# Attention and fp8 layer on one core: eleven score units placed among sixteen projection groups

## The chip, the cores and the metric

The kernel runs on one core of one Trainium2 chip. The metric is device time in microseconds, the median of several executions. The engines of the core are TensorE (PE in the profile, its weight loads PEld), VectorE (DVE), ScalarE (ACT), GpSimd (POOL) and SyncE (SP, which here only issues DMAs).

## What is computed

```python
def _layernorm(x, axis=-1, eps=1e-05): ...
# attention: 16 heads of 32, causal, rmsnorm and rotary embedding on q and k
qkv = jnp.einsum('bnh,hm->bnm', x, w_qkv)
q = rmsnorm(q, q_gamma)
k = rmsnorm(k, k_gamma)
q = q * cos + rotate_half(q) * sin
k = k * cos + rotate_half(k) * sin
scores = jnp.einsum('bhqd,bhkd->bhqk', q, k) / np.sqrt(HD)
scores = jnp.where(mask[None, None, :, :], scores, NEG)
attn = jax.nn.softmax(scores, axis=-1)
out = jnp.einsum('bhqk,bhkd->bhqd', attn, v)
...
x = x + _L0_attn_ref(_layernorm(x, axis=-1), ...)       # x is (4, 512, 512)
x = x + _L0_ffn_ref(_layernorm(x, axis=-1), L0_ffn_weight)   # both operands through fp8 e4m3, blocks of 128
```

## The kernel before

There are four batches of 512 rows and, in each, four groups of four heads: sixteen steps, numbered s = 4b + hg. A batch is four tiles of 128 rows. Most products are made of three matmuls on operands split into a high and a low part.

Step s does three things at once. TensorE projects q, k and v of step s + 2 from the normalised input (`project`, L469); it transposes the normalised and rotated q and k of step s + 1 (`transpose_qk`, L485); and it makes the scores of step s (`scores`, L497). The scores are only there for their row maxima. VectorE takes these (`row_max`, L1378), TensorE transposes them (`transpose_max`, L514), ScalarE negates them (`shift_row`, L1145) and a DMA lays them as one more row under q. Only then are the scores made again in transposed form with the maxima subtracted (`t_scores`, L533), put through exp on ScalarE and multiplied by v (`attend`, L553).

The scores come in eleven units, u = 0 to 10 (S_UNITS, L39). Unit 0 is the first row tile of four heads, 128 columns each; units 1 and 2 are the second tile, two heads of 256 columns each; units 3 to 6 the third tile, one head of 384 columns each; units 7 to 10 the fourth, one head of 512 columns each. They use two PSUM banks in turn, so unit u may start only when the maxima of unit u - 2 are done: `pe.wait_ge(s_max, NS * s + u - 1)` counts the finished units.

In steps 3 to 13 (L985) TensorE's order is a loop of sixteen projection groups c = 0 to 15, three matmuls each, four groups to a row tile. Behind some groups stands a unit of scores, and SCORES_AT (L60) says behind which: the position of c in that tuple is the unit's number. `transpose_qk` stands behind group 4 and ahead of a unit in the same place, `transpose_max` behind group 14 (MAX_AT, L61). Then come the value and sum products of the step before, and then the phase with the transposed scores (`t_phase`), into which the output projection, the feed-forward part or the transposition of the next batch is laced. `step_start` (L435) waits at the head of each step for PSUM banks, among others for the sums that VectorE adds into x.

VectorE's order is also written by hand (L1530). It takes the maxima of units 0 to 5, then `qk_lo` (L1371), the low part of the transposed q and k of step s + 1, then the maxima of units 6 to 10. In steps 6, 7, 10, 11 and 13, called quantising steps below, the operations that quantise two row tiles to fp8 (`ffn_quant`, L1441) stand between the maxima; in the first of a batch's two (6, 10, 13) `ffn_shift` (L1438) stands behind the maxima of unit 0. Steps 3, 4, 5, 8, 9 and 12 have none of this and are called plain steps. After the maxima VectorE normalises the attention output of the step before (`normalise`, L1397 to L1406), which needs the products that TensorE makes behind the loop. Steps 0 to 2, 14 and 15 have their own order, which does not use SCORES_AT.

Of the kernel before, what the change touches and what calls it, by code (L numbers as in the profile page):

```python
# [56 lines left out]
WFFN_DONE = {3: 2, 5: 3, 6: 4}  # L57
FIRST_STEPS = 3

SCORES_AT = (0, 1, 2, 4, 5, 6, 7, 9, 10, 11, 12)  # L60
MAX_AT = 14  # L61


# [19 lines left out]
def build_program(nc, x, w_qkv, w_out, q_gamma, k_gamma, w_ffn, rope, out):  # L83
    with ExitStack() as ctx:
# [330 lines left out]
        def _(pe):  # L415
# [69 lines left out]
            def transpose_qk(s):  # L485

                pe.wait_ge(s_rope, steps_done(s))
                if s == 1:
                    pe.wait_ge(s_qk_lo, 2)
                if not (isinstance(s, int) and s < 2):  # L490
                    pe.wait_ge(s_exp, NST * (s - 1))
                for i in range(2):
                    for t in range(TT):
                        mm = pe.transpose(tp[i][:, t * P:(t + 1) * P], rot[:, t, i * P:(i + 1) * P], ident[:])  # L494
                    mm.then_inc(s_qkT, 1)

            def scores(s, hg, u):  # L497
                t, heads = S_UNITS[u]
                if u == 0:
                    pe.wait_ge(s_stack, 16 * STACKS * (s + 1))  # L500
                if not (isinstance(s, int) and s == 0 and u < 2):
                    pe.wait_ge(s_max, NS * s + u - 1)
                bank = sp_[(NS * hg + u) % 2]
                q_st, k_st = q_stack[0:SPLIT_ROWS, hg % 2], k_stack[0:SPLIT_ROWS, hg % 2]
                width = (t + 1) * P

                for i, j in enumerate(heads):
                    lo = i * width
                    mm = pe.matmul(bank[:, lo:lo + width], q_st[:, j, t * P:(t + 1) * P],  # L509
                                   k_st[:, j, 0:width], start=(i == 0), stop=True,  # L510
                                   skip_group_check=True)
                mm.then_inc(s_S, 1)
# [461 lines left out]
            def body(b, first, last):  # L974
                for hg in range(FIRST_STEPS if first else 0, G):
# [9 lines left out]
                    for c in range(G * TT):  # L985
                        if more2:
                            project(s + 2, (hg + 2) % G, c // G, [c % G])
                        if c == G and more1:
                            transpose_qk(s + 1)
                        if c in SCORES_AT:  # L990
                            scores(s, hg, SCORES_AT.index(c))
                        if c == MAX_AT:
# [949 lines left out]
```

## Time and profile before

| | |
|---|---|
| median of 3 runs | 505.35 us (505.19 to 506.03) |
| the profiled execution | 507.57 us, of which the profile's span is 505.8 us |
| PE busy | 465.9 us (92%), 3268 matmuls |
| DVE busy | 396.7 us (78%) |
| POOL busy | 279.6 us (55%) |
| ACT busy | 228.0 us (45%) |

All times in the rows are microseconds from the start of the span. In a timeline, a row is a start, a duration and an instruction, and a bracket at its end is the idle time of the engine before it with what ended it. Matmuls are pipelined: the next one starts before the duration of the last is over, so the distance of two starts is what one costs.

### The profile page before, as it was taken

What the parts mean: (1) busy time and instruction counts of PE and PEld (TensorE: products, weight loads), DVE (VectorE), ACT (ScalarE), POOL (GpSimd) and SP (SyncE); (2) the same over time, 40 slices, a digit from 0 to 9 for tenths busy, and PEclk for the clock granted to TensorE, in tenths of its full rate; (3) what the DMA queues carried; (4) which work ended last, traced back from release to release, by engine and by line L of the source; (5) the groups of instructions that cost most, each with busy time, mean ns of one, the idle gap of its engine ahead of it and who ended that gap; (6) DMA issues with size and microseconds to landing.
All of it is one profiled execution on the core that took longest, in us unless ns stands there. A gap on an engine that the chain in (4) does not pass through costs nothing.

```text
span 505.8 us, 9106 instructions
## 1 busy us (share of the span) xinstructions
PE 465.9 (92%) x3268; PEld 345.5 (68%) x3268; DVE 396.7 (78%) x1029; ACT 228.0 (45%) x477; POOL 279.6 (55%) x197
## 2 busy tenths in 40 slices
PE   0998898999997999898999999898999989899997
PEld 0997666667674967566585968576686855558765
DVE  4899788876899668888886768878865788875783
ACT  2733366455536236353535445353534336254440
POOL 5277807592828083593928382684927268231362
PEclk9999999999999899999999999999999999999999
DMA  8806314423443130403473130403352040602002
GB/s 232 278 23 154 76 33 104 137 64 76 135 96 113 38 90 6 101 23 84 116 225 80 47 80 18 105 6 85 125 153 59 10 101 17 167 22 106 1 1 83
DMA packets 31901, 43.90 MB, mean 87 GB/s; under 512 B 7408, under 2 KB 12400, under 8 KB 31856
## 3 DMA queue, kind: packets, MB, share of 16 engines
q1 hardware_dynamic: 26048, 36.36, 26.7%
q10 hardware_dynamic: 5808, 6.95, 5.0%
q8 instruction: 26, 0.43, 0.4%
q14 instruction: 19, 0.16, 0.1%
HBM read 13.80 MB, written 4.19 MB: 36 GB/s over the span
## 4 chain that ended last, share of the span: by engine, by line
PE 62%; DVE 22%; POOL 5%; issue 4%; ACT 3%; DMA 2%; SPq 0%; ACTq 0%; POOLq 0%; DVEq 0%
PE sp L509 7%; PE pv L553 6%; PE gp L479 6%; PE tp L533 6%; DVE sp L1387 5%; PE dn L553 5%; PE gp L480 5%; PE gp L481 5%; PE tp L528 3%; PE tp L494 2%; ACT prob L1059 1%; DVE qkT_lo L1376 1%; DMA xh<-in_L_attn_x 1%; PE sp L568 1%; PE sp L572 1%
## 5 line engine op out<-in xcount | busy, mean ns | idle before, releaser
L1387 DVE CUSTOM_DVE_ANT_0 sp<-sp,mask_q 128x128 f32<-128x128 f32 (+3 forms) x256 | 121.4, 511 | 37.2 <-PE sp L509 35.7
L1059 ACT ACTIVATE prob<-tp 128x512 f32<-128x512 f32 x150 | 87.6, 600 | 60.7 <-PE tp L533 59.5
L479 PE MATMUL gp<-wqkv_hi,hT_hi 128*128 128x384 f32 x248 | 88.6, 357 | 5.1 <-DVE x L1461 3.0
L1793 POOL TENSOR_TENSOR ss<-ss,half_neg 128x32 f32<-128x32 f32 (+1 forms) x17 | 87.7, 5156 | 2.0 <-DVE ss L1630 1.7
L480 PE MATMUL gp<-wqkv_lo,hT_hi 128*128 128x384 f32 x248 | 84.7, 341 | 0.0
L481 PE MATMUL gp<-wqkv_hi,hT_lo 128*128 128x384 f32 x248 | 84.1, 339 | 0.0
L509 PE MATMUL sp<-k_stack,q_stack 96*128 96x128 f32 (+3 forms) x256 | 75.8, 352 | 8.1 <-DVE rowmax L1387 7.5
L1802 POOL TENSOR_TENSOR rot<-qk,rope_c 128x512 f32<-128x512 f32 x30 | 39.0, 1323 | 65.1 <-ACT qk L1034 61.2
L533 PE MATMUL tp<-q_stack,k_stack 97*128 97x384 f32 (+2 forms) x240 | 70.7, 361 | 0.0
L1034 ACT COPY qk<-gp 128x256 f32<-128x256 f32 x62 | 23.3, 375 | 87.6 <-PE gp L481 85.4
L509 PEld LDWEIGHTS sp<-k_stack,q_stack 96*128 96x128 f32 x256 | 44.7, 193 | 23.6 <-DVE rowmax L1387 21.8
L479 PEld LDWEIGHTS gp<-wqkv_hi,hT_hi 128*128 128x128 f32 x248 | 47.7, 193 | 14.5 <-issue 12.3
L480 PEld LDWEIGHTS gp<-wqkv_lo,hT_hi 128*128 128x128 f32 x248 | 47.8, 193 | 2.3
L481 PEld LDWEIGHTS gp<-wqkv_hi,hT_lo 128*128 128x128 f32 x248 | 47.3, 191 | 0.0
L333 POOL TENSOR_TENSOR tmp<-qk,rope_s 128x256 f32<-128x256 f32 x56 | 40.5, 755 | 6.6 <-DVE ss L1362 6.6
L528 PEld LDWEIGHTS tp<-ident_bf,mask_q 128*128 128x128 bf16 x150 | 14.4, 96 | 40.2 <-issue 21.7
L528 PE MATMUL tp<-ident_bf,mask_q 128*128 128x256 bf16 (+1 forms) x150 | 39.1, 261 | 2.9 <-ACT prob L1059 1.7
L553 PE MATMUL pv<-prob,v 128*32 128x512 f32 (+3 forms) x480 | 41.3, 439 | 0.0
L553 PE MATMUL dn<-prob,ones 128*32 128x512 f32 (+3 forms) x480 | 40.8, 435 | 0.0
L533 PEld LDWEIGHTS tp<-q_stack,k_stack 97*128 97x128 f32 x240 | 40.0, 197 | 0.1
L1387 DVE DVE_READ_ACCUMULATOR2_ANT rowmax<- 128x1 f32 x256 | 36.2, 141 | 0.1
L1810 POOL TENSOR_TENSOR rot<-rot,ss 128x1024 f32<-128x1024 f32 x15 | 28.9, 1923 | 3.0 <-DVE rot L1369 1.1
(253 smaller groups left out, 880.6 us busy)
## 6 DMA issues: line engine op xcount, KB each, us to landing
q_stack<-qkT_hi SPq DMA_DIRECT2D x128, 64.0 KB, 2.0
k_stack<-qkT_hi SPq DMA_DIRECT2D x100, 64.0 KB, 2.0
q_stack<-qkT_lo SPq DMA_DIRECT2D x64, 64.0 KB, 2.0
out<-x SPq DMA_DIRECT2D x16, 256.0 KB, 2.2
k_stack<-qkT_lo SPq DMA_DIRECT2D x48, 64.0 KB, 2.0
x<-in_L_attn_x SPq DMA_DIRECT2D x3, 1024.0 KB, 5.1
xh<-in_L_attn_x ACTq DMA_DIRECT2D x2, 1024.0 KB, 5.3
k_stack<-qkT_hi ACTq DMA_DIRECT2D x28, 64.0 KB, 2.1
```

The costliest lines, as they stand in the source:

```text
L333: eng.tensor_tensor(t4[:, :, i, :, h * HALF:(h + 1) * HALF], src, sin, ALU.mult).then_inc(s_sin, 1)
L479: pe.matmul(dst, a_hi[:, i, :], w_hi[:, i], start=(i == 0), stop=False)
L480: pe.matmul(dst, a_hi[:, i, :], w_lo[:, i], start=False, stop=False)
L481: mm = pe.matmul(dst, a_lo[:, i, :], w_hi[:, i], start=False, stop=(i == G - 1))
L509: mm = pe.matmul(bank[:, lo:lo + width], q_st[:, j, t * P:(t + 1) * P], k_st[:, j, 0:width], start=(i == 0), stop=True, skip_group_check=True)
L528: pe.matmul(bank[:].rearrange("p (a n) -> p a n", n=P)[:, 0:(n - 1) * step + 1:step, :], mask_q[:, N - P:N], ident_bf[:].unsqueeze(1).to_b ...
L533: mm = pe.matmul(bank[:, lo:lo + width], k_st[:, j, kt * P:(kt + 1) * P], q_st[:, j, kt * P:N], start=False, stop=True, skip_group_check=True)
L553: mm = pe.matmul(dst[c, kt * P:N], lhs, prob[:, u, lo:lo + N - kt * P], start=(kt == 0), stop=(last_chunk and n == len(by_kt) - 1), skip_g ...
L1059: act.activation(prob[:, v, :], tp[v % 2][:], ACT.Exp, scale=SM_SCALE).then_inc(s_exp, 1)
L1387: ins = dve.tensor_tensor_reduce(out=src, in0=src, in1=mask_q[:, N - w:N], scale=1.0, scalar=NEG, op0=ALU.add, op1=ALU.max, accum_out=m[:, ...
L1793: pool.tensor_tensor(dst, src, half_neg[:].to_broadcast([P, src.shape[-1]]), ALU.pow).then_inc(done, 1)
L1802: pool.tensor_tensor(r[:, :, i], raw[:, :, i], cos, ALU.mult).then_inc(s_cos, 1)
```

## The change

One tuple is different. Unit 3 goes from behind group 4, where it followed `transpose_qk`, to behind group 3. Units 4, 5 and 6 stay behind groups 5, 6 and 7. Units 7 to 10 go from behind groups 9 to 12 to behind groups 8 to 11. The maxima's transposition stays behind group 14. No instruction is added or removed on any engine, and the orders of the other engines are as before.

```diff
-SCORES_AT = (0, 1, 2, 4, 5, 6, 7, 9, 10, 11, 12)
+SCORES_AT = (0, 1, 2, 3, 5, 6, 7, 8, 9, 10, 11)
 MAX_AT = 14
```

## Rows read from the trace of the kernel before

**Rows 1.** The page: the chain by engine; score units' weight loads (count, busy, mean ns).

```profile
PE 62%; DVE 22%; POOL 5%; issue 4%; ACT 3%; DMA 2%; SPq 0%; ACTq 0%; POOLq 0%; DVEq 0%
...
L509 PEld LDWEIGHTS sp<-k_stack,q_stack 96*128 96x128 f32 x256 | 44.7, 193 | 23.6 <-DVE rowmax L1387 21.8
```

**Rows 2.** Waits of PE, 100 to 430 us: in total, times, longest.

```profile
PE sp L509 <- DVE rowmax L1387: 5.2, 14, 0.6
```

**Rows 3.** Timeline of PE in step 8, a plain step: start, duration, instruction.

```profile
251.69 0.41 PE L479 MATMUL gp<-wqkv_hi,hT_hi 128*128 128x384 f32 x1
...
254.16 0.51 PE L509 MATMUL sp<-k_stack,q_stack 96*128 96x256 f32 x2
...
255.04 0.34 PE L479 MATMUL gp<-wqkv_hi,hT_hi 128*128 128x384 f32 x1
...
257.15 0.35 PE L509 MATMUL sp<-k_stack,q_stack 96*128 96x384 f32 x1
...
259.79 0.40 PE L509 MATMUL sp<-k_stack,q_stack 96*128 96x512 f32 x1
260.03 0.34 PE L479 MATMUL gp<-wqkv_hi,hT_hi 128*128 128x384 f32 x1
...
260.58 0.49 PE L509 MATMUL sp<-k_stack,q_stack 96*128 96x512 f32 x1
260.91 0.34 PE L479 MATMUL gp<-wqkv_hi,hT_hi 128*128 128x384 f32 x1
...
263.50 0.27 PE L516 MATMUL sp<-ident,rowmax 128*16 128x128 f32 x1
```

**Rows 4.** Timeline of DVE in step 8.

```profile
254.73 0.14 DVE L1387 DVE_READ_ACCUMULATOR2_ANT rowmax<- 128x1 f32 x1
...
258.71 1.28 DVE L1376 TENSOR_TENSOR qkT_lo<-tp,qkT_hi 128x512 fp32r<-128x512 f32 x2
...
260.38 0.14 DVE L1387 DVE_READ_ACCUMULATOR2_ANT rowmax<- 128x1 f32 x1
...
267.10 0.72 DVE L1397 STREAM_TRANSPOSE att<-dn 128x512 f32<-128x512 f32 x1 [0.69 <-PE dn L553]
```

**Rows 5.** Timeline of PE in step 7, a quantising step: units 8, 10, maxima.

```profile
233.05 0.50 PE L509 MATMUL sp<-k_stack,q_stack 96*128 96x512 f32 x1 [0.57 <-DVE rowmax L1387]
...
235.20 0.50 PE L509 MATMUL sp<-k_stack,q_stack 96*128 96x512 f32 x1 [0.18 <-DVE rowmax L1387]
...
237.42 0.28 PE L516 MATMUL sp<-ident,rowmax 128*16 128x128 f32 x1 [0.67 <-DVE rowmax L1387]
```

**Rows 6.** Timeline of DVE in step 7: maxima of units 3 and 4.

```profile
228.57 0.57 DVE L1387 CUSTOM_DVE_ANT_0 sp<-sp,mask_q 128x384 f32<-128x384 f32 x1 [0.60 <-PE sp L509]
...
229.28 0.57 DVE L1387 CUSTOM_DVE_ANT_0 sp<-sp,mask_q 128x384 f32<-128x384 f32 x1
```

**Rows 7.** Timeline of PE and, below, DVE in step 6.

```profile
197.62 0.50 PE L509 MATMUL sp<-k_stack,q_stack 96*128 96x256 f32 x2
...
198.76 0.14 DVE L1387 DVE_READ_ACCUMULATOR2_ANT rowmax<- 128x1 f32 x1
...
201.00 0.57 DVE L1387 CUSTOM_DVE_ANT_0 sp<-sp,mask_q 128x384 f32<-128x384 f32 x1
```

**Rows 8.** Timeline of PE and, below, DVE in step 10.

```profile
310.15 0.50 PE L509 MATMUL sp<-k_stack,q_stack 96*128 96x256 f32 x2 [0.20 <-DVE rowmax L1387]
...
310.91 0.14 DVE L1387 DVE_READ_ACCUMULATOR2_ANT rowmax<- 128x1 f32 x1
```

**Rows 9.** Timeline of PE at the head of step 5: groups 0 and 4.

```profile
163.71 0.66 PE L479 MATMUL gp<-wqkv_hi,hT_hi 128*128 128x384 f32 x1 [2.99 <-DVE x L1461]
...
169.39 0.34 PE L479 MATMUL gp<-wqkv_hi,hT_hi 128*128 128x384 f32 x1
```

**Rows 10.** Windows: length, busy us of PE, PEld, DVE, ACT, POOL, then PEclk, DMA.

```profile
164.00:166.00 2.00, 2.00 (x9) 2.00 (x9) 0.39 (x2) 0.00 (x0) 1.08 (x1) 0.50 0.00 0
400.00:412.00 12.00, 10.58 (x62) 8.55 (x64) 11.57 (x34) 3.91 (x11) 2.56 (x2) 1.00 0.33 78
```

## The prediction, made before the changed kernel was run

> **What bounds the kernel now.** I read the page's chain first: most of it is TensorE, a fifth VectorE [rows 1]. So in most stretches every added wait of TensorE is added time, and in the rest it is VectorE that must not be held up. The list of TensorE's waits says where the two meet: in the middle of the kernel its commonest waits are those of a score unit for row maxima, 14 times and 5.2 us in all [rows 2]. The timelines of a plain and a quantising step then tell the two kinds of step apart.
>
> In plain step 8 TensorE runs through without a bracket. But unit 8, at 260.58, starts right behind the maxima of unit 6, which end at 260.38 + 0.14 = 260.52 [rows 3, 4]. It met its wait with nothing to spare, and its cost shows that: unit 7 takes 260.03 - 259.79 = 0.24, unit 8 takes 260.91 - 260.58 = 0.33 [rows 3]. In quantising step 7 TensorE waits at unit 8 (0.57), at unit 10 (0.18) and at the maxima's transposition (0.67) [rows 5], while VectorE works from the maxima of unit 4 on, at 229.28, with no bracket any more [rows 6]. There VectorE is the bound and TensorE has 1.4 us to give away.
>
> **One group moves to the other side of a wait.** A group costs 260.58 - 260.03 = 0.55 on the clock of step 8, of which 0.02 is the wait at its end; I take 0.53 [rows 3]. Before, unit 8 has groups 0 to 9 plus 10 ahead of it; now it has one group less. Its wait is the same. VectorE's order has `qk_lo` in front of the maxima of unit 6, and that block, 258.71 to 259.99, follows unit 5, which doesn't move [rows 4]. So VectorE can't be sooner.
>
> Plain steps: after the change TensorE comes to unit 8 at about 260.03, waits until about 260.58, and then still owes group 10. Unit 9 has group 10 ahead of it as it had group 11, unit 10 likewise, so these keep their distances; and between unit 10 and the maxima's transposition lie three groups in place of two. The transposition goes from 263.50 to 264.03, all behind it by as much. That is 0.53 in each of six plain steps, 3.2 us. No plain step has room on TensorE to take it in.
>
> Is it given back later? The next work of VectorE, the normalisation, waits for TensorE's products (0.69 idle) [rows 4], so it moves with them. The 2.99 wait at the head of step 5 is for VectorE's sum into x [rows 9]; that chain starts with such a normalisation, so it moves as well, and the losses of steps 3 and 4 pass through it.
>
> Quantising steps: TensorE comes to unit 8 one group sooner and waits 0.57 + 0.53 = 1.1 in place of 0.57 for the same maxima. Group 10 is then made behind unit 8, where group 11 was. Behind unit 10 (235.20) come its own 0.33, as unit 8's in step 8, and three groups, 1.59, which ends at 237.12; the maxima's transposition can't start before 237.42 [rows 5]. So the extra group fits into the 0.67 wait with 0.3 left. Cost nothing, as long as that cover holds; if it were gone it would be 0.53 a step here too.
>
> **Unit 3 ahead of the keys' transposition.** The same work lies ahead of unit 4 as before (groups up to 5, the transposition, unit 3), so unit 4 would stay at 257.15. What is new is unit 3's own wait: it needs the maxima of unit 1. In step 8 these end at 254.73 + 0.14 = 254.87, and unit 3 would start at 255.04 [rows 3, 4]. That is 0.17 ahead, less than the 0.19 that a load of its weights takes [rows 1], so a part of the load is laid bare. Bounds: nothing, and the 0.09 by which unit 8 is dearer than unit 7 [rows 3]. I take 0.06, since the lead is nearly the load. It holds up unit 4 and with it VectorE's chain to unit 8, so it is lost in plain and quantising steps alike: five plain steps (in step 5 the early groups run at the low clock and the lead is long) and steps 7, 11 and 13, which have leads of 0.18 or less: 8 x 0.06 = 0.5 us.
>
> In step 6 it is more. There `ffn_shift` waits for GpSimd and the maxima of unit 1 end at 198.76 + 0.14 = 198.90. Unit 2 starts at 197.62; from unit 2 over group 3 it is 255.04 - 254.16 = 0.88 in step 8 [rows 3], so unit 3 would start at 198.50 [rows 7]. It waits to 198.96 and has its load bare: 0.55 in all. Unit 4 then comes 0.55 later, at about 201.15, and its maxima, now at 201.00 [rows 7], at about 201.5. VectorE is the chain from there, so 0.5 us is lost. In step 10 unit 3's time would be 310.15 + 0.88 = 311.03 and the maxima end at 311.05 [rows 8]: wait and bare load, some 0.17.
>
> VectorE gets the maxima of unit 3 done sooner, and that brings nothing: the next ones need unit 4. The transposition of q and k is some 0.25 later, and so are the copy and the DMAs that fill the stacks of step s + 1. Their users are the low part at 258.71 [rows 4], which waits for the maxima of unit 5 anyway, and the next step. I cost this at nothing; if the copy were late, its 0.25 would be paid at unit 8. SyncE's and GpSimd's orders are as they were.
>
> **The sum.** 3.2 + 0.5 + 0.5 + 0.2 = 4.4 us. The profiled execution took 507.57, so it would take 512.0; the median of the runs stands 2.2 lower, at 505.35, and the forecast on it is 509.8. The lower bounds of the terms (no bare loads, step 6 taken in) give 3.2; the upper ones (0.09 in nine steps, 0.6 in step 6, and 0.3 in step 10) give 4.9.
>
> One term has a larger spread. After the 2.99 wait of step 5 the clock was at 0.50 [rows 10], that is 1.2 GHz. From group 0 to group 4 step 5 takes 169.39 - 163.71 = 5.68 us against 255.04 - 251.69 = 3.35 us in step 8: 2.3 us [rows 3, 9]. All this lies 1.2 us later after the change, and where the clock falls and rises need not move with it. So 2.3 less, if it doesn't fall, or as an estimate 1 more.
>
> **Rivals.** First, slower by the clock. In quantising step 13 the three waits add up to 1.4 us and the clock is 1.00 over the whole step [rows 10]; now 1.1 us of it is in one piece, ahead of unit 8. If that makes the clock fall as in step 5, it costs up to 2.3 us each time: one fall gives 512.1, five give 521. For it speaks that a wait did bring the low clock in step 5; against it that 1.1 us is far from 2.99, and that the total in the step is hardly changed.
>
> The Trainium skill has a rule beside this row ("TensorE: Matmul & The Clock Gate", section "A second HAM failure mode: psum-queue depth-cycling"): short idle spells between groups of matmuls, repeated often, can make the clock swing between its two levels. By that rule the 521 above would be the outcome; the trace of before, with three such spells a step at a clock of 1.00, does not bear it out so far.
>
> Second, no change: the losses are taken in by later waits. It needs VectorE's work that ends the waits of later steps not to hang on TensorE's products. The 2.99 at step 5 would swallow the 1.2 of steps 3 and 4, and the maxima's wait in the quantising steps (0.3 left in each) 1.5 more. That leaves 1.7, and with the clock of step 5 gained nothing: 505.3 to 507. Against it speaks the bracket at the normalisation [rows 4].
>
> Third, faster. The place is VectorE between the maxima of units 3 and 4 in quantising steps. It idled 0.60 ahead of the maxima of unit 3 in step 7 [rows 6]; if its chain were set by that and not by unit 4, it would start up to 0.6 sooner there and in steps 10, 11 and 13, together at most 2.4 us (step 6 has no such gap), and with the losses of the plain steps taken in: 503.0 or a little more. The point where it decides is whether unit 4 is there by then. In step 7 its maxima start at 229.28 [rows 6], after unit 4 and not after VectorE's own work, so I hardly believe it.
>
> That the change doesn't do what it says is ruled out by its form: the positions rise, and every unit is still issued once.
>
> **Chances.** The forecast 0.81, with its own range 507.3 to 511.0, and up to 512.2 with a clock that falls once more or stays low longer; the clock rival 0.06; no change 0.08; faster 0.05. The range 507.2 to 512.2 leaves out the last two and the dearer half of the clock rival. About 0.2% (1.0 us) is what a measurement of this kernel can tell from no change: faster than 504.3 has 0.05, within has 0.08, slower 0.87.
>
> **What would show it.** In step 8's timeline: a bracket of about 0.55 at unit 8, behind row maxima, and 0.33 to the next group; three groups between unit 10 and the maxima's transposition, which lies 0.6 later counted from group 0. In steps 7 and 11: about 1.1 at unit 8, 0.18 at unit 10, and 0.1 to 0.3 at the maxima's transposition, at a distance from group 0 that grew by less than 0.1. In step 6: a bracket of 0.4 to 0.5 at unit 3. The wait for maxima at score units grows by 3 us in plain and by 2.7 us in quantising steps. It is wrong if unit 8 in the plain steps starts without a wait, if the clock is low in a step where it was not, or if the maxima's transposition in a quantising step has no wait left.

## The result, and the profile after

The changed kernel takes 511.29 us (median of 4 runs, 510.16 to 512.77), beside 505.69 us for the kernel before on the same chip. The ratio is 1.0089, with a 95% interval of 1.0057 to 1.012: it is slower. This ratio and those below are not quotients of the medians; that quotient is 1.0111 here, inside the same interval. On the median of 505.35 that stands ahead of the prediction the ratio gives 509.9 us, and the interval 508.2 to 511.4. The profiled execution took 512.77 us with a span of 511.0 us, 5.2 us more than before. Of these, 1.0 us lies ahead of step 3, where both kernels have the same instructions in the same order (unit 0 of step 3 at 111.52 in place of 110.49). It arises before the first scores, which start anywhere from 46.34 to 48.34 us in the traces of this document; why is open.

The page after has the same busy times within 1% and a little more VectorE in its chain. The second line is the group of the score units on TensorE: count, busy, mean ns, and then the idle time in front, with what ended most of it. The third is that of their weight loads.

```profile
PE 60%; DVE 24%; issue 5%; POOL 5%; ACT 3%; DMA 2%; SPq 0%; ACTq 0%; POOLq 0%; DVEq 0%
...
L509 PE MATMUL sp<-k_stack,q_stack 96*128 96x128 f32 (+3 forms) x256 | 75.7, 351 | 12.8 <-DVE rowmax L1387 12.3
...
L509 PEld LDWEIGHTS sp<-k_stack,q_stack 96*128 96x128 f32 x256 | 44.8, 194 | 31.0 <-DVE rowmax L1387 28.9
```

TensorE's waits from 100 to 435 us are summed up in one row. Those at score units were 5.2 us in 14 pieces [rows 2] and are now:

```profile
PE sp L509 <- DVE rowmax L1387: 9.9, 21, 1.0
```

Step 8, plain, on TensorE; it answers to [rows 3]. The rows are units 2, 3, the transposition of q and k, units 4, 7, 8, and the maxima's transposition:

```profile
257.33 0.50 PE L509 MATMUL sp<-k_stack,q_stack 96*128 96x256 f32 x2
...
258.20 0.34 PE L509 MATMUL sp<-k_stack,q_stack 96*128 96x384 f32 x1
...
258.91 1.03 PE L494 MATMUL tp<-ident,rot 128*128 128x128 f32 x8
...
260.31 0.34 PE L509 MATMUL sp<-k_stack,q_stack 96*128 96x384 f32 x1
...
262.42 0.40 PE L509 MATMUL sp<-k_stack,q_stack 96*128 96x512 f32 x1
...
263.74 0.51 PE L509 MATMUL sp<-k_stack,q_stack 96*128 96x512 f32 x1 [0.40 <-DVE rowmax L1387]
...
267.20 0.27 PE L516 MATMUL sp<-ident,rowmax 128*16 128x128 f32 x1
```

Unit 7 to unit 8 was 260.58 - 259.79 = 0.79 us with group 10 between them. Now it is 263.74 - 262.42 = 1.32 us with group 9 between them, 0.53 more. The reason stands on VectorE at the same place [rows 4]: the low part, and then the end of the maxima of unit 6 at 263.55 + 0.14 = 263.69, right ahead of unit 8:

```profile
261.87 1.28 DVE L1376 TENSOR_TENSOR qkT_lo<-tp,qkT_hi 128x512 fp32r<-128x512 f32 x2
263.07 0.56 DVE L1387 CUSTOM_DVE_ANT_0 sp<-sp,mask_q 128x384 f32<-128x384 f32 x1
263.55 0.14 DVE L1387 DVE_READ_ACCUMULATOR2_ANT rowmax<- 128x1 f32 x1
```

Step 7, quantising, on TensorE, as [rows 5]: units 8 and 10, the last matmul ahead of the maxima's transposition and the transposition itself; below them, on VectorE, the end of the maxima of unit 10.

```profile
236.20 0.51 PE L509 MATMUL sp<-k_stack,q_stack 96*128 96x512 f32 x1 [0.98 <-DVE rowmax L1387]
...
238.35 0.50 PE L509 MATMUL sp<-k_stack,q_stack 96*128 96x512 f32 x1 [0.19 <-DVE rowmax L1387]
...
240.10 0.34 PE L481 MATMUL gp<-wqkv_hi,hT_lo 128*128 128x384 f32 x1
240.58 0.28 PE L516 MATMUL sp<-ident,rowmax 128*16 128x128 f32 x1
...
240.39 0.14 DVE L1387 DVE_READ_ACCUMULATOR2_ANT rowmax<- 128x1 f32 x1
```

The wait of 0.57 has become 0.98, and that of 0.67 has gone from the row. The transposition is still set by VectorE: it starts 0.05 us after the maxima of unit 10, which end at 240.39 + 0.14 = 240.53. The added group fills most of the time up to it. What is left doesn't show as a bracket, since the end of a matmul is modelled, but in the distance of the two starts, 240.58 - 240.10 = 0.48 us, where one matmul of a group costs about 0.18: 0.3 us.

The distance from the start of unit 0 to the maxima's transposition tells for each step what happened between them. It is worked out from the timeline of TensorE of each profiled execution (step 8 before: 263.50 - 252.29 = 11.21):

| step | 3 | 4 | 5 | 6 | 7 | 8 | 9 | 10 | 11 | 12 | 13 |
|---|---|---|---|---|---|---|---|---|---|---|---|
| kind | plain | plain | plain | quant | quant | plain | plain | quant | quant | plain | quant |
| before | 11.20 | 11.86 | 13.04 | 13.40 | 13.37 | 11.21 | 11.20 | 13.57 | 13.37 | 11.19 | 13.36 |
| after | 11.73 | 12.42 | 13.58 | 13.89 | 13.36 | 11.73 | 11.75 | 13.80 | 13.36 | 11.73 | 13.38 |
| difference | 0.53 | 0.56 | 0.54 | 0.49 | -0.01 | 0.52 | 0.55 | 0.23 | -0.01 | 0.54 | 0.02 |

The plain steps sum to 3.24 us, the quantising ones to 0.72, all to 3.96. In step 5 the first groups ran at the low clock in both traces, for the same time: unit 4 stands 6.68 us behind unit 0 before and 6.69 after. Between the loops little changed: step 11 waits 0.82 us in place of 0.52 for the DMA of the maxima.

### The profile page after: what moved, and what is told of

Its sections match the earlier page's. It is cut to its first block, busy times and chain, and to the rows that moved or that the text cites. A ratio compares the mean times of both kernels' runs of the same rounds, so it can differ in the third digit from the quotient of the medians.

```text
span 511.0 us, 9106 instructions
## 1 busy us (share of the span) xinstructions
PE 468.6 (92%) x3268; PEld 346.1 (68%) x3268; DVE 397.0 (78%) x1029; ACT 227.7 (45%) x477; POOL 279.4 (55%) x197
## 3 DMA queue, kind: packets, MB, share of 16 engines
HBM read 13.80 MB, written 4.19 MB: 35 GB/s over the span
## 4 chain that ended last, share of the span: by engine, by line
PE 60%; DVE 24%; issue 5%; POOL 5%; ACT 3%; DMA 2%; SPq 0%; ACTq 0%; POOLq 0%; DVEq 0%
PE sp L509 6%; PE pv L553 6%; PE tp L533 6%; DVE sp L1387 6%; PE gp L479 5%; PE dn L553 5%; PE gp L480 5%; PE gp L481 5%; PE tp L528 3%; DVE qkT_lo L1376 3%; PE tp L494 2%; ACT prob L1059 1%; DMA xh<-in_L_attn_x 1%; PE sp L568 1%; PE sp L572 1%
## 5 line engine op out<-in xcount | busy, mean ns | idle before, releaser
L479 PE MATMUL gp<-wqkv_hi,hT_hi 128*128 128x384 f32 x248 | 89.9, 363 | 5.1 <-DVE x L1461 3.0
L1362 DVE TENSOR_REDUCE ss<-tmp 128x32 f32<-128x1024 f32 x15 | 18.2, 1215 | 16.4 <-ACT tmp L1039 16.4
```

What stands on the lines that cost most here:

```text
L479: pe.matmul(dst, a_hi[:, i, :], w_hi[:, i], start=(i == 0), stop=False)
```

## Experiments

### Unit 3 alone, and units 7 to 10 alone

```diff
-SCORES_AT = (0, 1, 2, 4, 5, 6, 7, 9, 10, 11, 12)
+SCORES_AT = (0, 1, 2, 3, 5, 6, 7, 9, 10, 11, 12)    # first kernel
+SCORES_AT = (0, 1, 2, 4, 5, 6, 7, 8, 9, 10, 11)     # second kernel
```

> The kernel before with unit 3 alone moved, from behind group 4 to behind group 3. My theory: the plain steps lose nothing, since group 10 still stands ahead of unit 8. Step 6 loses about 0.5 us and step 10 about 0.2 us, because unit 3 now waits for the maxima of unit 1; in all 0.7 us, ratio to before 1.001. The rival that the loss comes from unit 3 and from the later transposition of the keys expects most of the change's 4 us here (ratio 1.008).

> The kernel before with units 7 to 10 alone moved up by one group. My theory: a wait of 0.4 us ahead of unit 8 in each of the six plain steps and 0.53 us more from unit 0 to the maxima's transposition there, nothing in the five quantising steps, 3.2 us in all, ratio to before 1.006. The rival that unit 3 and the transposition carry the loss expects 0 to 0.5 us (1.000 to 1.001).

Unit 3 alone: ratio 1.0025 (1.0 to 1.0049), 508.69 us beside 507.99. Units 7 to 10 alone: 1.0055 (1.0031 to 1.0078), 510.17 us. The second is clear. The interval of the first reaches down to no change; its runs scatter by 3.4 us and can't resolve an effect of 0.7 us. The steps are sharper:

| step | 3 | 4 | 5 | 6 | 7 | 8 | 9 | 10 | 11 | 12 | 13 |
|---|---|---|---|---|---|---|---|---|---|---|---|
| unit 3 alone | 11.18 | 11.88 | 12.49 | 13.91 | 13.36 | 11.21 | 11.18 | 13.81 | 13.34 | 11.19 | 13.38 |
| units 7 to 10 alone | 11.74 | 12.39 | 12.99 | 13.37 | 13.37 | 11.74 | 11.74 | 13.58 | 13.37 | 11.74 | 13.34 |

The two halves don't overlap. Unit 3 costs 0.51 us in step 6 and 0.24 in step 10 and nothing in any other step, though it holds up the transposition of q and k everywhere. The last four units cost 0.53 to 0.55 us in steps 3, 4, 8, 9 and 12, and nothing in the quantising steps. Step 5 can't be read across executions, since its first groups ran at the low clock for unlike lengths (below).

### The new places in plain steps alone, and in quantising steps alone

```diff
+SCORES_OLD = (0, 1, 2, 4, 5, 6, 7, 9, 10, 11, 12)
+PLAIN = (3, 4, 5, 8, 9, 12)
+MOVE_PLAIN = True     # False in the second kernel
 ...
-                        if c in SCORES_AT:
-                            scores(s, hg, SCORES_AT.index(c))
+                        at = SCORES_AT if (s in PLAIN) == MOVE_PLAIN else SCORES_OLD
+                        if c in at:
+                            scores(s, hg, at.index(c))
```

> The new places in the plain steps 3, 4, 5, 8, 9 and 12 only, the old ones in the quantising steps. My theory: 3.2 us more than before, ratio 1.006. The rival that the longer waits of the quantising steps carry the loss expects under 1 us here.

> The new places in the quantising steps 6, 7, 10, 11 and 13 only. My theory: 0.7 us more than before, all of it in steps 6 and 10 (0.5 and 0.2); in steps 7, 11 and 13 the wait at unit 8 grows from 0.57 to about 1.0 us and the wait at the maxima's transposition shrinks from 0.67 to 0.2 us or less, with the distance from unit 0 to it unchanged. The rival expects 3 us or more here (ratio 1.006).

Plain alone: ratio 1.0056 (1.0034 to 1.0079). Quantising alone: 0.9995 (0.9968 to 1.0022), which can't be told from no change; the expected 0.7 us lies inside that interval. By the steps, plain alone has 11.73, 12.40, 11.73, 11.73 and 11.74 in steps 3, 4, 8, 9 and 12, and its quantising steps stand within 0.02 us of before. Quantising alone has 13.91 and 13.76 in steps 6 and 10, 0.51 and 0.19 more than before, 13.37, 13.37 and 13.39 in steps 7, 11 and 13, and plain steps within 0.02 us of before (step 5 aside). Most of the loss sits in the plain steps, and the rival, that it is the long waits of the quantising steps, falls.

### The low part out of the way in plain steps

The changed kernel, with the block that I hold to be the cause moved on VectorE:

```diff
                     for u in range(NS):
                         row_max(s, hg, u)
-                        if u == 5 and not (last and hg == 3):
+                        if u == (NS - 1 if s in PLAIN else 5) and not (last and hg == 3):
                             qk_lo(s + 1)
```

> The changed kernel, with VectorE's low part of the next step's q and k moved from behind the maxima of unit 5 to behind those of unit 10, in the plain steps only. My theory: it is this block that keeps unit 8 waiting; with it gone the waits of 0.40 us at unit 8 in the plain steps vanish and so does the 0.53 us in each of them, so about 3 us come back and what is left over the kernel before is the 0.7 us of steps 6 and 10 (ratio to before about 1.001). The rival that the keys' later transposition or the order of groups and units on TensorE alone costs the time expects no gain over the changed kernel (ratio 1.008).

Ratio to before 0.9982 (0.996 to 1.0005), where the changed kernel had 1.0089 and 1.001 was expected. TensorE's order is that of the changed kernel, so neither the groups nor the keys' transposition cost the time by themselves. Steps 3, 4, 8, 9 and 12 came to 11.06, 11.56, 11.05, 11.07 and 11.06, which is 0.13 to 0.30 below the kernel before; 0.11 of it is unit 8, whose 0.02 wait and 0.09 dearer start in [rows 3] are gone. Steps 6 and 10 kept their 13.91 and 13.80. The block between the maxima of units 5 and 6 is shown to be what keeps unit 8 waiting.

### Without the cover behind unit 10

The changed kernel with the maxima's transposition one group sooner:

```diff
-MAX_AT = 14
+MAX_AT = 13
```

> The changed kernel with the maxima's transposition behind group 13 in place of 14. My theory: in the quantising steps the third group behind unit 10 is what fills the wait for the maxima of unit 10; without it that wait is 0.5 us longer in each of five steps, and their distance from unit 0 to the end of the loop grows by as much: 2.0 to 2.6 us more than the changed kernel, ratio to before 1.013. In the plain steps nothing changes. The rival that this cover is not needed expects the changed kernel's time.

Ratio to before 1.0158 (1.0115 to 1.0201), 516.0 us: the right sign, but 0.7% above the changed kernel where 0.4 to 0.5% was expected. The wait for the last maxima is back, at 0.67 us. From unit 0 of step 7 to unit 0 of step 8 it is 257.30 - 227.80 = 29.50 us against 255.47 - 227.22 = 28.25 in the changed kernel: 1.25 more, of which the group explains 0.53. The five quantising steps lose 0.9 to 1.4 us each in this way, the plain steps are even (step 3 to 4: 23.32 both), and step 14 is 1.1 shorter. What the group doesn't explain is in VectorE's small operation on the square sums, and here it is in this kernel, with what GpSimd was doing and two of TensorE's waits behind it:

```profile
245.34 1.25 DVE L1364 TENSOR_SCALAR ss<-ss 128x32 f32<-128x32 f32 x1
...
245.28 2.52 POOL L1802 TENSOR_TENSOR rot<-qk,rope_c 128x512 f32<-128x512 f32 x2
...
249.78 0.38 PE L587 MATMUL gp<-ident_bf,q 128*128 128x128 bf16 x4 [0.30 <-DVE x L1454]
...
256.70 0.41 PE L479 MATMUL gp<-wqkv_hi,hT_hi 128*128 128x384 f32 x1 [0.32 <-DVE x L1454]
```

and the same operation and GpSimd's in the changed kernel:

```profile
244.54 0.22 DVE L1364 TENSOR_SCALAR ss<-ss 128x32 f32<-128x32 f32 x1
...
243.44 1.28 POOL L1820 TENSOR_TENSOR q<-xh 128x512 bf16<-128x512 f32 x1
244.68 2.53 POOL L1802 TENSOR_TENSOR rot<-qk,rope_c 128x512 f32<-128x512 f32 x2
```

Counted from unit 0, the copies of the last tile's q, k and v and with them the square sums come 0.2 us later here, while GpSimd keeps its time. So the small operation begins 0.06 us after the first of two GpSimd operations and not 0.14 us before it, and takes 1.25 us in place of 0.22. It ends at 246.59, where the first of GpSimd's two, at half of 2.52 us, ends too. The sums into x behind it come 1.2 us later in the step, and TensorE now waits for them twice. That GpSimd is the cause is argued from these times; no run has this kernel without its operation.

### The shift of the feed-forward normalisation later

The changed kernel, with `ffn_shift` behind the maxima of unit 1:

```diff
-                        if half == 0 and u == 0 and not first:
+                        if half == 0 and u == 1 and not first:
                             ffn_shift(b - 1)
```

> The changed kernel with VectorE's shift of the feed-forward normalisation (which waits for GpSimd) behind the maxima of unit 1 in place of unit 0. My theory: the 0.5 us of step 6 and the 0.2 us of step 10 come from unit 3 waiting for maxima that this operation holds up; the bracket at unit 3 in step 6 (0.30) vanishes and step 6 is back at 13.4 us from unit 0 to the maxima's transposition, unless the quantisation that hangs on the shift now starts later by as much. The rival that the longer wait in front of unit 8 carries the loss of step 6 expects it unchanged at 13.9 us.

Ratio to before 1.0065 (1.0041 to 1.0089). The bracket at unit 3 of step 6, which in the changed kernel reads as below, with the shift and its wait for GpSimd on VectorE under it,

```profile
200.29 0.51 PE L509 MATMUL sp<-k_stack,q_stack 96*128 96x256 f32 x2
...
201.61 0.44 PE L509 MATMUL sp<-k_stack,q_stack 96*128 96x384 f32 x1 [0.30 <-DVE rowmax L1387]
...
200.61 0.16 DVE L1438 SCALAR_TENSOR_TENSOR f_nm<-f_mv,f_rs 128x4 f32<-128x4 f32 x1 [0.37 <-POOL f_rs L1793]
```

is gone here, and the step is at 13.62, half way back from 13.89 to 13.40. The other half turned up on VectorE, whose first quantising operation now waits for ScalarE, and with it the maxima of unit 2:

```profile
199.83 0.35 PE L509 MATMUL sp<-k_stack,q_stack 96*128 96x384 f32 x1
...
200.60 0.69 DVE L1414 TENSOR_REDUCE amax<-y 128x4 f32<-128x512 f32 x1 [0.90 <-ACT y L1074]
```

In step 10 nothing is gained (13.85), and step 13 lost 0.26. So unit 3's wait does come from this shift, but there is no free place for it one unit later.

### The low part behind all maxima, and then behind the quantisation

From here on the aim is a better kernel. First the kernel before with the block behind unit 10 in all steps, then behind the last quantising operation as well:

```diff
-                        if u == 5 and not (last and hg == 3):
+                        if u == NS - 1 and not (last and hg == 3):     # first kernel
+                        if u == NS - 1 and not quant and not (last and hg == 3):     # second
                             qk_lo(s + 1)
 ...
                         for k in range(NS - 1 - QC_V, QC_V):
                             ffn_quant(b - 1, quant[1], k)
+                        qk_lo(s + 1)     # second kernel
```

> The kernel before, with the same block moved behind unit 10 in all steps. My theory: nothing in the plain steps; in the quantising steps the maxima from unit 6 on come 1.1 us sooner and the three waits of TensorE (1.4 us) shrink to 0.3 us or less. Step 13 may not pass its gain on, since GpSimd's chain ends behind it. 4 to 5 us less than before, ratio 0.991. If the DMAs of the low parts come too late for the next step, waits for them appear at unit 0 and the gain is smaller.

> The kernel before, with VectorE's low part of the next step's q and k behind unit 10 in plain steps and behind the whole quantisation in quantising steps. In the run before this one the block stood ahead of the last quantising operations, so GpSimd got them no sooner, and TensorE lost about 1 us at the head of steps 7, 8, 11 and 12 waiting for VectorE's sums into x. My theory: these waits vanish, since quantisation, GpSimd's chain and the sums all come 1.1 us sooner. About 5 us less than the kernel before, ratio 0.990. If the sums wait for something else, the waits at the heads stay and the ratio is that of the run before, 0.996.

The first gave 0.996 (0.994 to 0.9981), half of what was expected. Inside the loop the gain is there: the quantising steps come to 12.18 to 12.40 in place of 13.36 to 13.57. It is given back at the next head. In the rows below (TensorE at the maxima of step 7 and at the head of step 8, then VectorE and GpSimd between them) GpSimd's sine part ends at 247.18, VectorE waits 0.89 us for it, and its sums into x, which stand behind that, keep TensorE waiting 1.03 us. GpSimd had got the second tile's values no sooner, because the moved block stood in front of them.

```profile
236.57 0.28 PE L516 MATMUL sp<-ident,rowmax 128*16 128x128 f32 x1 [0.68 <-DVE rowmax L1387]
...
251.83 0.41 PE L479 MATMUL gp<-wqkv_hi,hT_hi 128*128 128x384 f32 x1 [1.03 <-DVE x L1454]
...
247.21 1.25 DVE L1369 TENSOR_TENSOR rot<-rot,tmp 128x1024 f32<-128x1024 f32 x1 [0.89 <-POOL tmp L333]
...
244.37 2.81 POOL L333 TENSOR_TENSOR tmp<-qk,rope_s 128x256 f32<-128x256 f32 x4
```

The second kernel lets the quantisation go first. Ratio 0.9889 (0.9855 to 0.9924), 501.92 us beside 506.88. Its rows at the same two places show no wait at the head any more, and step 8 begins 14.9 us behind the maxima in place of 15.9:

```profile
235.34 0.28 PE L516 MATMUL sp<-ident,rowmax 128*16 128x128 f32 x1 [0.67 <-DVE rowmax L1387]
...
250.23 0.56 PE L509 MATMUL sp<-k_stack,q_stack 96*128 96x128 f32 x4
```

### The same with the new places

The same move of the block on the changed kernel:

```diff
-SCORES_AT = (0, 1, 2, 4, 5, 6, 7, 9, 10, 11, 12)
+SCORES_AT = (0, 1, 2, 3, 5, 6, 7, 8, 9, 10, 11)
```

> The same on the changed kernel, with the new places of the units. My theory: without the block ahead of unit 8 the new places of units 7 to 10 cost nothing any more, and only unit 3's waits in steps 6 and 10 (0.7 us) are left: equal to the other run of this job within 1 us, ratio 0.991. The rival that the new order on TensorE costs time by itself expects it 3 to 4 us above that run (0.998).

Ratio 0.9882 (0.984 to 0.9924), 501.45 us: the same as the other. The new places, dear behind the old order of VectorE, cost nothing here. Steps 3, 8, 9 and 12 are at 11.05 to 11.07, equal to or below the 11.07 to 11.36 of the kernel with the old places, and step 6 has its 0.5 us from unit 3 (12.71 against 12.19). Both are about 1% below the kernel before and 2% below the changed one.

## Why the prediction was right, and where it was not

**Plain steps.** Predicted 0.53 in each of six and 3.2 in all; the profile has 0.52 to 0.56 and 3.24. The mechanism is shown three ways: the last four units alone bring it, the plain steps alone bring it, and taking VectorE's block away removes it. The wait at unit 8 was to read 0.55 and reads 0.40, since a bracket counts from the modelled end of the matmul before; the distance of starts has the full 0.53. For the same reason the waits at score units grew by 4.7 us in all, where 3 and 2.7 were named.

**It is not given back later.** Right: the 2.99 wait of step 5 is still 3.0 us, though steps 3 and 4 came 1.1 us later. The rival of no change needed it to swallow them.

**Quantising steps.** Predicted nothing in steps 7 and 11 beyond the bare load; measured -0.01 both. The wait at unit 8 was to be 1.1 and is 0.98, and the 0.3 that were to be left of the cover are there. One sign that I had named was badly put: I wrote that the forecast was wrong if the maxima's transposition had no wait left. Its bracket has gone, yet it still starts 0.05 us behind the last maxima. That this cover is needed was right too, but its loss was put at 0.53 a step and is 1.25 in step 7: the group costs its 0.53, and the delay of the square sums, which the prediction didn't have, the rest.

**Unit 3's own wait.** The step that failed is the bare weight load, 0.06 us in each of eight steps, 0.5 us in the sum. It is nothing. In step 8 unit 3 starts at 258.20 and the transposition behind it at 258.91, 0.71 later, which is a bare group (0.53) and 0.18 for the unit, as cheap as unit 4; with unit 3 alone, steps 3, 4, 7, 8, 9, 11, 12 and 13 stay within 0.03 us of before. A lead of 0.17 us was enough. In step 6, 0.5 was predicted and 0.49 measured, in step 10 0.17 and 0.23. In these two the maxima are late. The run with the shift moved shows by what in step 6; in step 10 it brought nothing back.

**The keys' transposition.** Costed at nothing for its delay, and so it is: the kernel with unit 3 alone has it later in all steps and loses nothing in eight of them.

**The sum.** 4.4 was forecast, with 0.5 of it for the bare loads; the other terms, 3.9, are the 3.96 of the loops. From step 3 on the profiled execution took 5.2 - 1.0 = 4.2 us more. What the loops don't hold is mostly the wait for the maxima's DMA in step 11, 0.82 in place of 0.52, and that is not shown to be the change's: with the same places in step 11 it reads 0.48 in the kernel with the quantising steps alone and 0.37 in the one with the shift later. So it is partly luck that 509.9 stands beside the forecast of 509.8. A term of 0.5 was too many, time that the forecast doesn't name took its place, and the interval is 3.2 us wide. The forecast's own range, 507.3 to 511.0, isn't what its terms give either: 3.2 less the clock's 2.3 would be 506.3, and 4.9 with 1 more 511.3.

**The clock at step 5.** Predicted as a spread of up to 2.3 us, not as a term. The changed kernel's profile had the low clock there again, as before, but the plain steps alone did not: 11.74 us from unit 0 to the maxima in place of 13.58, with the clock at full level. These are the windows of the changed kernel and of that one at the head of step 5 (length, busy time of PE, PEld, DVE, ACT and POOL, granted clock, DMA):

```profile
163.00:173.00 10.00, 7.15 (x32) 7.14 (x33) 6.84 (x23) 3.12 (x7) 4.07 (x2) 0.66 0.01 2
```

```profile
163.00:173.00 10.00, 7.04 (x49) 6.08 (x42) 7.81 (x26) 4.80 (x9) 4.80 (x2) 1.00 0.01 2
```

The waits in front are of the same length, 3.0 us, and ten microseconds hold 32 matmuls in the one and 49 in the other. This is also much of the scatter between executions. Among 35 of the kernel before, those with a mean granted clock of 1.00 took 504.84 to 506.07 us, those with 0.993 took 507.36 to 510.52.

How long the clock is low differs by kernel, and the ratios contain it. The kernel before had a mean clock of 0.993 or less in 39 of its 71 runs beside the experiments. The five kernels that come to step 5 later by the losses of steps 3 and 4 (the changed one and those with units 7 to 10 alone, the plain steps alone, the shift later and the transposition of the maxima sooner) had it in 4 of 38. The one with the low part out of the way in plain steps, which loses nothing there, had it in 6 of 12. So the losses of the plain steps are partly hidden in the ratios by a clock that is low for less time; why it is so is open. Runs on one chip with a mean clock of 1.00 are free of it: 504.84 to 506.07 us (six of the kernel before), 505.43 to 506.78 (four with the quantising steps alone), 509.68 and 510.12 (two with the plain steps alone).

**The rival of a clock that falls in quantising steps** did not come. The Trainium skill's rule on repeated short idle spells ("TensorE: Matmul & The Clock Gate", section "A second HAM failure mode: psum-queue depth-cycling") is not borne out by this trace: with 0.98 and 0.19 us of idle in each of the five quantising steps the granted clock was 1.00 over all of them, and they kept their length but for unit 3's waits.

**The rival of a faster VectorE chain** fell as well: with unit 3 sooner, the maxima of unit 4 still waited for unit 4, as in this row of step 7 of the changed kernel, and steps 7 and 11 gained 0.01 us.

```profile
232.44 0.57 DVE L1387 CUSTOM_DVE_ANT_0 sp<-sp,mask_q 128x384 f32<-128x384 f32 x1 [0.75 <-PE sp L509]
```

## What to carry to other kernels

Moving work on a busy engine past a wait that another engine sets, and that was just met, cost here the work moved (0.52 to 0.56 us for a group of 0.53) in every stage where nothing later in the same stage waits. Where a later wait stands on the same chain, the work fitted into it. So read for each unit how far ahead of it its releaser ended, and look first at what the other engine has queued in front of that release: here the order of VectorE, not that of TensorE, was worth changing. When such a block is moved, look for all who wait behind its new place: behind the maxima but ahead of the quantisation it gained 0.4%, behind both 1.1%.

## What the runs showed of the hardware

A VectorE operation on 128 x 32 elements took 0.22 us or 1.25 us according to 0.2 us of difference in its start against GpSimd. The long one began 0.06 us after a GpSimd operation had begun and ended within 0.05 us of its end. The short one began 0.14 us before that GpSimd operation, in the last 0.18 us of the one ahead of it, and ended 0.04 us behind that one. It was long in all five quantising steps with the maxima's transposition moved, and in none of them in the changed kernel. The Trainium skill describes a lock that would do this ("SBUF — State Buffer", section "SBUF: two separate sides"): of a VectorE operation of certain kinds and a GpSimd operation, the one that starts first has their common port pair for its whole length. The ends of the operations agree with that; no run here took the GpSimd operation away. The second thing is the clock: after a wait of the same 3.0 us at the head of step 5 TensorE was granted 0.50 (1.2 GHz) for some microseconds in the traces of both kernels, and 1.00 (2.4 GHz) throughout in that of the plain steps alone.
